# One chain of inverse roots on GpSimd, a new order of the local layers, and both parts in one block

## The edit

Both parts stand in one block, without a meeting of engines. The local weights of the first layer, the rotary tables and the mask are loaded and prepared by pieces within the attention's steps. The deviations of the layer norms and the norms of q and k are computed by one chain on GpSimd, of two turns, the second of a higher order. `to_unit` scales q and k, not k alone, so that `scale_max`, `keep_q_norm` and the scale in the exponential go. All lists of the local layers are in a new order, the pipeline is up to two steps deeper, and the PSUM banks are dealt out anew. On the sync engine, the pieces of the list keep their order apart from `load_resid` and `store_out`; its indices are one step older, as it runs a step ahead. Cut to its core (the removed order of TensorE and VectorE stands in the listing above):

```diff
+        def load_local():
+            sp.dma_start(wqkv_in[:, :], wqkv[0]).then_inc(kept["attn_in"], 16)
+            sp.dma_start(table0[:, :, :, :, :].rearrange("p t a b d -> p t (a b d)"),
+                         tables.rearrange("(t p) a b d -> p t (a b d)", p=P)).then_inc(table_in, 16)
+            for l in range(LAYERS):
+                for i, w in enumerate((q_scale, k_scale)):
+                    sp.dma_start(qk_scale[:, l, 0, i, :], w[l].partition_broadcast(P)).then_inc(scale_in, 16)
+                    for half in range(2):
+                        sp.dma_start(qk_scale[:, l, 1, i, half * (DH // 2):(half + 1) * (DH // 2)],
+                                     w[l, (1 - half) * (DH // 2):(2 - half) * (DH // 2)].partition_broadcast(P)).then_inc(scale_in, 16)
+            sp.dma_start(mask0[:, :], mask).then_inc(mask_in, 16)
+            wait_apart(sp, pad_ready, 1, passed_sp)
+            for part in range(2):
+                sp.dma_start(w1_in[:, part, 0:HID], w1[0, :, part * HID:(part + 1) * HID]).then_inc(kept["feed_in"], 16)
+
         def store_norm(b, k):
             wait_apart(sp, tiles_normed, b + 1, passed_sp)
             sp.dma_start(batch_tiles(work, b), x_sum[:, k & 1, :]).then_inc(ln_done, 16)
@@ -169,15 +197,18 @@
         for u in range(2):
             wait_apart(sp, xt_ready, u + 1, passed_sp)
             load_x(2 + u, u)
+        load_local()
         with sp.Fori(1, NB // 2 - 1) as i:
             for u in range(2):
                 store_norm(2 * i + u - 2, u)
                 wait_apart(sp, xt_ready, 2 * i + u + 1, passed_sp)
                 load_x(2 * i + u + 2, u)
-        for b in range(NB - 4, NB):
+        for b in range(NB - 4, NB - 1):
             store_norm(b, b)
-        sp.wait_ge(ln_done, 16 * NB)
-        sp.wait_ge(base_stored, 16 * NB)
+        wait_apart(sp, slot_ready, 1, passed_sp)
+        wait_apart(sp, ln_done, 16 * (NB - 1), passed_sp)
+        shift_tokens(sp, x_slot_l, work[:, 0:TILES, :], kept["x_loaded"])
+        store_norm(NB - 1, NB - 1)
...
+        def split_local(s):
+            if s < 7:
+                dve.wait_ge(kept["attn_high"], s - 3)
+                part = slice((s - 4) * INNER, (s - 3) * INNER)
+                last = nc.vector.tensor_tensor(wqkv_parts[:, 1, part], wqkv_in[:, part], wqkv_parts[:, 0, part].bitcast(F32), ALU.subtract)
+                if s == 6:
+                    last.then_inc(kept["attn_split"], 1)
+            elif s == 7:
+                dve.wait_ge(kept["feed_high"], 1)
+                nc.vector.tensor_tensor(w1_parts[:, 1, :, :], w1_in[:, :, :], w1_parts[:, 0, :, :].bitcast(F32), ALU.subtract)\
+                    .then_inc(kept["feed_split"], 1)
+            else:
+                dve.wait_ge(mask_in, 16)
+                nc.vector.tensor_copy(mask_b[:, :], mask0[:, :])
+                nc.vector.tensor_copy(ident_b[:, :], ident[:, :])
+
         def step(i, s, past, more):
             n = ROUND * i + s
+            if 4 <= past <= 8:
+                split_local(past)
...
         def step(s, l):
             load_x(at(s, 0))
-            store_out(at(s, 4), layer_at(s, 4, l))
-            load_resid(at(s, 2), layer_at(s, 2, l))
-            shift_mid(at(s, 2))
-            mix_v(at(s, 1))
-
-        load_attention(0)
-        sp.dma_start(table0[:, :, :, :, :].rearrange("p t a b d -> p t (a b d)"),
-                     tables.rearrange("(t p) a b d -> p t (a b d)", p=P)).then_inc(table_in, 16)
-        load_scales()
-        sp.dma_start(mask0, mask).then_inc(mask_in, 16)
-        load_feed(0)
+            load_resid(at(s, 4), layer_at(s, 4, l))
+            store_out(at(s, 7), layer_at(s, 7, l))
+            shift_mid(at(s, 3))
+            mix_v(at(s, 2))
+
...
         def step(s, l):
+            turn_half(at(s, 2), 2, 0, ((at(s, 2), z_taken, 4, 1),))
+            up_value(at(s, 4), 0, ((at(s, 2), ptB_taken, 4, 3), (at(s, 5), x_written, 1, NB + 1),))
+            turn_half(at(s, 2), 3, 1, ((at(s, 2), z_taken, 4, 2),))
+            turn_half(at(s, 2), 3, 0, ((at(s, 2), ptA_taken, 4, 3),))
+            weigh_v(at(s, 2), 2, ((at(s, 4), gelu_done, 3, 2), (at(s, 2), ptB_taken, 4, 2),))
             weigh_v(at(s, 2), 3, ((at(s, 2), ptB_taken, 4, 4),))
+            project_v(at(s, 1), 0, ((at(s, 2), z_taken, 4, 3), (at(s, 1), rope_done[1], 4, 3),))
+            project_v(at(s, 1), 1, ((at(s, 2), ptA_taken, 4, 4), (at(s, 1), rope_done[0], 4, 2),))
+            up_gate(at(s, 4), 2, ((at(s, 4), gated_done, 3, 1),))
             project_v(at(s, 1), 2, ((at(s, 1), v_taken, 4, 1),))
             turn_x(at(s, 0), ((at(s, 1), v_taken, 4, 2),))
+            project_v(at(s, 1), 3, ((at(s, 4), gelu_done, 3, 3), (at(s, 2), ptB_taken, 4, 3), (at(s, 1), rope_done[1], 4, 4),))
+            up_value(at(s, 4), 1, ((at(s, 1), v_taken, 4, 3), (at(s, 2), z_taken, 4, 3), (at(s, 4), gelu_done, 3, 2),))
+            turn_normed(at(s, 3), ((at(s, 2), z_taken, 4, 4), (at(s, 4), h3_taken, 1, 1),))
+            turn_k(at(s, 1), 0, ((at(s, 1), v_taken, 4, 4),))
+            turn_q(at(s, 1), 0, ((at(s, 4), gated_done, 3, 2), (at(s, 1), v_taken, 4, 3),))
+            project_qk(at(s, 0), 0, 1, ((at(s, 3), h3_taken, 1, 1), (at(s, 2), z_taken, 4, 4), (at(s, 1), rope_done[0], 4, 4),))
+            turn_k(at(s, 1), 1, ((at(s, 1), ck_taken, 4, 1),))
+            turn_q(at(s, 1), 1, ((at(s, 1), cq_taken, 4, 1),))
+            project_qk(at(s, 0), 0, 0, ((at(s, 0), hT_low, 1, 1),))
+            turn_k(at(s, 1), 2, ((at(s, 1), ck_taken, 4, 2),))
+            turn_q(at(s, 1), 2, ((at(s, 1), cq_taken, 4, 2),))
+            project_qk(at(s, 0), 1, 1, ((at(s, 0), rope_done[1], 4, 1),))
+            turn_k(at(s, 1), 3, ((at(s, 1), ck_taken, 4, 3),))
+            turn_q(at(s, 1), 3, ((at(s, 1), cq_taken, 4, 3),))
+            project_qk(at(s, 0), 1, 0, ((at(s, 0), rope_done[0], 4, 1),))
+            project_qk(at(s, 0), 2, 0, ((at(s, 1), ck_taken, 4, 4),))
+            project_qk(at(s, 0), 2, 1, ((at(s, 1), cq_taken, 4, 4),))
             scores(at(s, 1), 0, ((at(s, 2), exp_done, 4, 3),))
             scores(at(s, 1), 1, ((at(s, 2), exp_done, 4, 4),))
+            up_value(at(s, 4), 2, ((at(s, 0), rope_done[0], 4, 2), (at(s, 1), v_taken, 4, 2), (at(s, 2), ptA_taken, 4, 4), (at(s, 5), gated_done, 3, 3),))
+            project_qk(at(s, 0), 3, 0, ((at(s, 0), rope_done[1], 4, 2),))
+            project_out(at(s, 2), layer_at(s, 2, l), 0, ((at(s, 0), rope_done[1], 4, 3), (at(s, 1), cq_taken, 4, 4), (at(s, 4), gated_done, 3, 2),))
             project_out(at(s, 2), layer_at(s, 2, l), 1, ())
+            project_qk(at(s, 0), 3, 1, ((at(s, 0), rope_done[0], 4, 3),))
             project_out(at(s, 2), layer_at(s, 2, l), 2, ())
+            scores(at(s, 1), 2, ((at(s, 1), exp_done, 4, 1),))
             project_out(at(s, 2), layer_at(s, 2, l), 3, ())
+            turn_half(at(s, 1), 0, 1, ((at(s, 0), rope_done[1], 4, 4), (at(s, 1), ck_taken, 4, 4),))
+            turn_half(at(s, 1), 0, 0, ((at(s, 4), gated_done, 3, 3), (at(s, 0), rope_done[0], 4, 2),))
             scores(at(s, 1), 3, ((at(s, 1), exp_done, 4, 2),))
+            down(at(s, 4), layer_at(s, 4, l), 0, ((at(s, 1), ptB_taken, 4, 1), (at(s, 4), gelu_done, 3, 3),))
+            turn_half(at(s, 1), 1, 0, ((at(s, 0), rope_done[0], 4, 4), (at(s, 3), h3_taken, 1, 1),))
+            turn_half(at(s, 1), 1, 1, ((at(s, 2), mid_done, 1, 1), (at(s, 0), rope_done[1], 4, 3),))
+            down(at(s, 4), layer_at(s, 4, l), 1, ())
+            down(at(s, 4), layer_at(s, 4, l), 2, ())
+            up_gate(at(s, 3), 0, ((at(s, 1), ptB_taken, 4, 2), (at(s, 2), mid_done, 1, 1), (at(s, 4), gated_done, 3, 2),))
+            down(at(s, 4), layer_at(s, 4, l), 3, ())
+            weigh_v(at(s, 1), 0, ((at(s, 1), ptA_taken, 4, 1),))
+            weigh_v(at(s, 1), 1, ((at(s, 1), ptA_taken, 4, 2),))
+            turn_half(at(s, 1), 2, 1, ((at(s, 4), x_written, 1, NB + 1), (at(s, 1), ptB_taken, 4, 1),))
+            up_gate(at(s, 3), 1, ((at(s, 3), gelu_done, 3, 1),))
+
+        run_local(pe, step, 4)
...
                     last = nc.scalar.activation(probs[:, j % 2, u, :], bank[:, S_AT[j] + h, m * P:(m + 1) * P], ACT.Exp,
-                                                bias=negmax[:, j % 2, h, m:m + 1], scale=q_norm[:, m, 2 * j + h:2 * j + h + 1],
+                                                bias=negmax[:, j % 2, u:u + 1],
                                                 accum_out=sums[:, j % 2, u:u + 1])
...
-        @if_there
-        def keep_q_norm(n):
-            dve.wait_ge(chain_qk, CHAIN_QK * n + CHAIN_QK)
-            if not is_first(n):
-                dve.wait_ge(exp_done, 4 * n)
-            nc.vector.tensor_copy(q_norm[:, :, :], rnorm[:, :, 0:LHEADS]).then_inc(q_norm_ready, 1)
 
...
         @if_there
         def row_max(n, j):
             dve.wait_ge(s_ready, 4 * n + j + 1)
-            nc.vector.tensor_reduce(rawmax[:, j % 2, :, :], bank[:, S_AT[j]:S_AT[j] + 2, :].rearrange("p h (m c) -> p h m c", c=P),
```

(193 more changed lines are left out.)

423 lines of the change are left out of this document (177 added, 246 removed).

## The program it belongs to

```python
x = L0_attn_x                                             # (16, 512, 128)
x = _layernorm(x + attn(x))                               # 16 heads of 64, attn(x) = x + softmax(q k^T / 8) v w_o
# two local layers, 8 heads of 64, window of 64 tokens:
h = shift_token(x)                                        # upper half of the features comes from the token before
q, k, v = split(h @ wqkv)
q = l2norm(q) * qs;  k = l2norm(k) * ksc
q, k = rotary_xpos(q, k)
x = x + local_attention(8 * q, k, v) @ wo                 # own window and the one before, masked
h = layernorm(shift_token(x)) * lg + lb
a, g = split(h @ w1 + b1)
x = x + (a * gelu(g)) @ w2 + b2
# at the end:
x = _layernorm(x_before_local + x_after_local)
```

## Baseline

| what | us |
|---|---|
| median of 3 runs | 3520.82 (3519.63 to 3521.83) |
| time of the profiled execution | 3517.41 |
| span of the profile | 3515.6 |
| busy over the span: PE, DVE, ACT, POOL | 3131.3, 2616.9, 2358.1, 1661.9 |
| 60 to 1860 us (attention): PE busy | 1771.03 of 1800 |
| 2060 to 2660 us (local layers): PE, DVE, ACT, POOL busy | 507.41, 488.92, 425.28, 328.56 of 600 |
| the same stretch: granted clock of PE, as a share of 2.4 GHz | 0.93 |
| 2060 to 3400 us: PE idle ahead of `weigh_v` (L1039), waiting for `v_mix` | 121.1 |
| the same: PE idle ahead of `turn_half` (L1023), ahead of `turn_normed` (L1061) | 45.7, 38.8 |
| the same: DVE busy on `scale_max` (L1401) | 91.3 |
| the same: DVE busy on the chain of roots (L663, L664, L665) | 41.3, 40.2, 36.8 |
| the same: POOL busy on `to_unit` (L1586), with 512 columns | 113.4 |
| one `shift_mid`: issue of its three transfers (L839, L840, L841) | 0.68, 0.71, 6.54 |

### One profiled run, no edit

The page is one execution under the profiler, slowest core; times in us unless marked ns, Lnnn a source line. Parts: engine busy times, 40 slices in busy tenths (PEclk is TensorE's granted clock), DMA queues, the critical chain, the costliest instruction groups (busy, mean ns, idle before and its releaser), DMA issues. The chain is left out here.

```text
span 3515.6 us, 77939 instructions
## 1 busy us (share of the span) xinstructions
PE 3131.3 (89%) x25728; PEld 2208.3 (63%) x25728; DVE 2616.9 (74%) x4896; ACT 2358.1 (67%) x6102; POOL 1661.9 (47%) x2200
## 2 busy tenths in 40 slices
PE   7999999999999999999994788888888888888885
PEld 4666656666666666666662567666667666667664
DVE  5777777777777777777774688888888888888873
ACT  5666666666666666666662676777777777777773
POOL 2344434444444344444443655555555555555551
PEclk9999999999999999999996899999999999999997
DMA  3000000000000000000001111111111111111111
GB/s 86 1 10 10 4 8 10 10 9 3 11 10 10 2 10 11 10 1 7 7 7 47 32 31 31 31 33 33 33 32 25 38 43 42 45 43 32 42 42 29
DMA packets 118965, 81.30 MB, mean 23 GB/s; under 512 B 79346, under 2 KB 108060, under 8 KB 116636
## 3 DMA queue, kind: packets, MB, share of 16 engines
q1 hardware_dynamic: 118684, 77.80, 9.2%
HBM read 19.08 MB, written 8.39 MB: 8 GB/s over the span
## 5 line engine op out<-in xcount | busy, mean ns | idle before, releaser
L538 POOL TENSOR_SCALAR probs<-probs,rec 128x512 f32<-128x512 f32 x1024 | 695.3, 692 | 969.9 <-DVE rec L370 952.7
L491 ACT ACTIVATE probs<-bank,negmax 128x512 f32<-128x512 f32 x1024 | 693.2, 684 | 318.5 <-DVE negmax L365 296.5
L365 DVE TENSOR_REDUCE negmax<-bank 128x2 f32<-128x1024 f32 x512 | 623.2, 1217 | 370.4 <-PE bank L246 370.4
L255 PEld LDWEIGHTS bank<-ident,probs 128*128 128x128 f32 x4096 | 452.0, 141 | 224.5 <-issue 165.5
L255 PE MATMUL bank<-ident,probs 128*128 128x128 f32 x4096 | 573.3, 278 | 10.6 <-issue 8.6
L1571 POOL TENSOR_TENSOR rot<-rot,rot_sin 128x1024 f32<-128x1024 f32 x128 | 304.3, 2378 | 435.3 <-DVE rot_sin L1359 435.2
L273 PE MATMUL bank<-probsT,v 128*64 128x512 f32 x2048 | 496.8, 606 | 0.9 <-DVE x_sum L395 0.9
L1213 ACT ACTIVATE probs<-bank,negmax,q_norm 128x128 f32<-128x128 f32 x1024 | 454.5, 476 | 63.6 <-DVE negmax L1401 56.8
L246 PE MATMUL bank<-kT,qT 64*128 64x512 f32 x3072 | 464.4, 419 | 1.8 <-DVE kT L360 1.4
L485 ACT ACTIVATE probsT<-bank 128x512 f32<-128x512 f32 x512 | 305.7, 597 | 224.9 <-PE bank L255 224.8
L246 PEld LDWEIGHTS bank<-kT,qT 64*128 64x128 f32 x3072 | 266.9, 185 | 228.7 <-issue 117.8
(11 more groups left out here) (114 smaller groups left out, 5637.8 us busy)
## 6 DMA issues: line engine op xcount, KB each, us to landing
v_mix<-v SPq DMA_DIRECT2D x32, 512.0 KB, 4.6
v_mix<-v SPq DMA_DIRECT2D x32, 384.0 KB, 5.9
x_slot<-in_L_attn_x SPq DMA_DIRECT2D x16, 256.0 KB, 3.0
work<-in_L_attn_x SPq DMA_DIRECT2D x8, 512.0 KB, 7.4
work<-x_sum SPq DMA_DIRECT2D x16, 256.0 KB, 2.3
resid<-x_base SPq DMA_DIRECT2D x16, 256.0 KB, 2.1
x_slot<-work SPq DMA_DIRECT2D x32, 128.0 KB
h_in<-x_mid SPq DMA_DIRECT2D x32, 128.0 KB
```

The costliest lines, as they stand in the source:

```text
L255: last = nc.tensor.transpose(bank[:, 4 + h, k * P:(k + 1) * P], probs[:, t, h, k * P:(k + 1) * P], ident[:, :])
L365: nc.vector.tensor_reduce(negmax[:, t, :], bank[:, 2 * (t % 2):2 * (t % 2) + 2, :], AX_X, ALU.max, negate=True).then_inc(max_ready, 1)
L491: last = nc.scalar.activation(probs[:, t, h, :], bank[:, 2 * (t % 2) + h, :], ACT.Exp, bias=negmax[:, t, h:h + 1], accum_out=sums[:, t, h: ...
L538: nc.gpsimd.tensor_scalar(probs[:, t, h, :], probs[:, t, h, :], rec[:, t, h:h + 1], 1.0, ALU.mult, ALU.mult).then_inc(normed, 1)
```

## On the chip

Slower: a run takes 2.2% more time than it did.

| | before | after |
|---|---|---|
| median, us | 3521.32 (3519.63 to 3525.95, 4 runs) | 3600.27 (3597.84 to 3603.43, 4 runs) |
| span of the profile, us | 3515.6 | 3599.6 |

The ratio is 1.0223, with a 95% interval of 1.0205 to 1.024: the change makes the kernel slower by 79 us.

What follows compares the result with a forecast made beforehand. The prediction took a 48.0 us loop through several engines to bound the local layers, growing to 52.5 us. It summed 3520.8 + 140 - 38 + 15 = 3638 us, likeliest 3630, in a range of 3430 to 3690.

Steps and rivals of the forecast that it cites:

- A loop through several engines bounds the local layers, not TensorE's work: Local layers: one turn through several engines takes 48.0 us and sets the time; TensorE is busy only 507 of 600 us.
- The last term, from `add_mid` to `weigh_v`: Local step, over the shift transfers and mix_v behind them: stays at 15.7 us, as shift_mid and mix_v keep their order.
- The new list of TensorE lengthens the way from `weigh_v` to the first scores: Local step: 19.35 us, less 1.4 of waiting, plus 5.3 for four projections, three feed-forward products and one transpose group.
- The middle term, from the first scores to `add_mid`: Local step: grows from 12.94 to about 13.5 us, as add_mid now stands behind the reciprocal of the second exponential.
- the steps: Local layers: each turn takes 52.5 us, 4.5 more than before, which costs 140 us over some 31 steps.
- The handover gives 38 us: Handover to local layers: TensorE's 41.95 us wait for the first shifted tokens; early loads and no meeting save some 38.
- The deeper pipeline costs some 12 us at the end: End of the kernel: the deeper pipeline adds some 12 us.
- the preparation within the attention: Attention, ahead of the local layers: preparing inside it costs 3 us.
- The sum of my terms: Whole kernel: 3520.8 + 140 - 38 + 15 = 3638 us, with the likeliest time put at 3630.

## Looking back

### Why the prediction was right in direction and too high in size

The main cause of the slowdown is where the new lists put `add_mid`. In the local layers one step is as long as a loop: `weigh_v` (the product of probabilities and v) on TensorE, the lists of TensorE and VectorE up to `add_mid` (the sum behind the attention), three transfers that shift its result by a token, `mix_v` (the transfers of v for neighbouring windows) behind them in the sync engine's list, `weigh_v`. The new order has `add_mid` 35.69 us after `weigh_v` instead of 32.29, and the rest of the loop stays (15.55 against 15.70 us). With nothing but the last quarter of `project_out` and `add_mid` moved forward, the distance was 32.26 us again and the kernel took 3500.9 us instead of 3600.3, below the 3521 of the kernel before. In the kernel after, `add_mid` stands 18.6 us deep in a stretch of VectorE's list without a wait, which begins 17.1 us after `weigh_v`; with the two pieces moved, it waits some 0.7 us a step for TensorE's `project_out` instead.

Point by point:

- *A loop through several engines bounds the local layers, not TensorE's work.* Right. With `mix_v` put ahead of the shift, and nothing else, the kernel before fell from 3522.2 to 3443.2 us; after the change VectorE was busy 141 us less and the kernel was slower.
- *The last term, from `add_mid` to `weigh_v`, stays at 15.7.* It was 15.55 us.
- *The new list of TensorE lengthens the way from `weigh_v` to the first scores, from 19.35 to 23.25 us.* It was 23.67 (2353.18 to 2376.85). But the first scores are no longer a point on the path: VectorE's last wait ahead of `add_mid`, for the transpose of k, ended at 2370.25 us, 6.6 us before them. So the two terms were summed over a point that the path no longer goes through, and that their sum came within 1.3 us of the turn is in part luck.
- *The middle term, from the first scores to `add_mid`, grows from 12.94 to about 13.5.* This step was mis-sized: it fell to 12.02 us. I let it end with the second exponential; in fact VectorE works through its list there without a pause (16.00 us busy of the 16 from 2376 to 2392). That list had lost `scale_max`, which may be why it is shorter; no run tried that. The turn was therefore 51.2 us, not 52.5, and the mean over 30 steps 50.9, so that the steps cost 98.7 us where I had 140.
- *The handover gives 38 us.* This step failed: at the transpose of the second sequence's tokens only 20.9 us were gained, the cost of the preparation taken off. The wait of 41.95 us went, and one of 20.14 came behind it, because the sync engine issued 17 us of small weight loads before the second sequence's tokens. With these tokens first, the kernel took 3588.2 us, 12 us less.
- *The deeper pipeline costs some 12 us at the end.* It was 6.2, from the last transpose of a sequence's tokens (`turn_x`) to the end. For the preparation within the attention I had 3 us: TensorE's last attention product started at 1874.89 us against 1871.04 before, and at 1872.98 in the run with the tokens ahead of the small weights, so the 3 was about right.

The sum of my terms was 117 us and the spans of the two profiles differ by 84. The steps were put 41 us too high and the end 6; the start, handover and preparation together, was put at -35 where it was -20.9, 14 us too low. These leave 33 us too much, and the forecast of 3630 lay 30 above the 3600.

What the prediction did not see at all is the second loop. The shifted tokens go through their moments, the chain of roots on GpSimd and `norm_mid` (the layer norm's scaling) back to `add_mid`, and with `mix_v` first this took 50.65 us a step, so that the swap that gave the kernel before 79 us gave the kernel after only 14 (3586.1 us). Of these, `norm_mid` makes 7.41 us, because the one chain of roots releases `norm_mid` on VectorE and `to_unit` (the division of q and k by their norms) on GpSimd at the same moment; it took 1.11 us in a kernel where `to_unit` was over when it began. With `mix_v` first and `to_unit` over k alone, which leaves q undivided by its norm, the kernel took 3441.8 us; without `mix_v` first the same cut of `to_unit` was worth nothing (3600.0 us). So taking one loop away doesn't return the change's gain; its larger `to_unit`, which is what made `scale_max` superfluous, is then paid for, by the trace, in `norm_mid` on VectorE.

VectorE had 141 us less to do and the kernel took 79 us longer: the loop grew, and VectorE's idle time with it. What the removal of this work alone is worth, with the old order of the lists, was not tried.

### What to carry to other kernels

When engines work through fixed lists, find the loop that closes from one step to the next and add up its pieces, along the waits that end last and not along pieces that only seem to stand between; a change is worth what it does to the distance between the loop's instructions, whatever it does to busy time. Before a wait is taken out, measure the next loop under it: here two loops of 51.2 and 50.7 us lay on each other, and the piece they share (`add_mid`) was the lever for both (99 us, with no work removed). A piece that releases two engines at once should not start, on the two of them, work that holds each other up.

### What the runs showed of the hardware

**VectorE held by GpSimd, piece by piece.** `norm_mid` is a tensor_scalar of 128x128 elements. Its median was 341 ns where `to_unit` was over before it (`to_unit` over k alone), 1935 ns beside `to_unit` with 1024 columns (`mix_v` first), and 1079 ns beside `to_unit` with 512 columns (both edits). Each piece of VectorE lasted as long as one of GpSimd. The Trainium skill, page "SBUF — State Buffer", section "Who interferes with whom", says that VectorE contends with GpSimd in its modes that use two ports, and of the port pair that the two engines share: "Whoever issues first gets the shared pair for the whole instruction; the other **fully blocks** (not throttle)", and it counts tensor_scalar among VectorE's instructions that can take it. The trace agrees, with 7.41 us for VectorE's four pieces beside 7.48 for GpSimd's, which started 0.15 us earlier; in which mode VectorE ran, no run shows.

**A shift by one partition that trickles.** Two of the three shift transfers are of 128 and 127 KB, and the third one's issue takes 6.6 us. The DMA view of the kernel after from 2338 to 2353 us, 40 slices (busy share in tenths, rate) and the sizes:

```profile
DMA  0000085000000000000000000096929390997400
GB/s 0 0 0 0 1 210 139 14 16 14 16 16 17 18 18 18 18 18 18 18 18 18 18 18 19 18 236 132 306 44 350 66 284 16 328 360 213 131 0 0
...
late<-x_mid SPq DMA_DIRECT2D x1, 128.0 KB
late<-x_mid SPq DMA_DIRECT2D x1, 127.0 KB
late<-x_mid SPq DMA_DIRECT2D x1, 0.8 KB
```

The first goes at 139 to 210 GB/s; then the rate is 14 to 19 GB/s over some 19 slices of 0.375 us, about 7 us, with a busy share that rounds to nothing, and the transfers of `v_mix` run at up to 360 GB/s after it. About 17 GB/s over 7 us is 119 KB, so it is the second transfer, over partitions 1 to 127, that trickles. The Trainium skill, page "DMA: Bandwidth & Descriptors", section "Why a DMA increments its semaphore by 16 and not by 1", says that the number of DMA engines is the largest up to 16 that divides the slowest dimension of both sides, and gives 127 partitions as a case with one engine. The trace agrees as far as rates go: about a tenth of the first transfer's. A shift in other pieces, which might take a good part of the 6.6 us out of both loops, was not tried.

**The clock after a wait.** In the kernel after, TensorE's granted clock was 0.50, the 1.2 GHz level, in the 3.6 us behind the wait of 9.55 us, and the 64 matmul pieces of `weigh_v` took 3.68 us; some 4 us later, with a clock of 1.00, the same number took 2.02. In the kernel before, behind a wait of up to 4.8 us, `weigh_v` took 3.68 us at a clock of 0.50 as well. Over the 28 steps of that kernel between 2060 and 3400 us it took from 2.89 to 3.68 us, 3.47 in the mean, and in every step of the kernel after 3.68. So such a wait costs some 0.9 to 1.7 us more than its own length in `weigh_v` alone, on the path that ends last. It does so in both kernels, and of the 3.3 us that a step became longer it makes 0.2.
